# Graph-network stack on eight cores: another order of the opening loads

## The edit

The list of loads on SyncE is put in another order: the l0 pack goes ahead of the second x, the first adjT ahead of the columns and the third x, the late pack behind all of adj. A new step, second_wave, makes SyncE wait until the l0 pack has landed before it issues the third adjT and what follows. No other engine's list is touched.

```diff
--- before.py
+++ after.py
@@ -236,6 +236,10 @@
 
                 sp.wait_ge(first_fillers, 1)
 
+            def second_wave():
+
+                sp.wait_ge(l0_loaded, 16)
+
             def turn_high(k):
                 g = STEP_GROUP[k]
                 sp.wait_ge(state_hi_done, k + 1)
@@ -246,13 +250,13 @@
                 sp.wait_ge(state_ready, k + 1)
                 sp.dma_start_transpose(graphs(node_lo[g][:]), state_lo[g][:]).then_inc(lo_turned[g], 16)
 
-            load_x(0); pace_loads(); load_fold(); load_hh(); load_x(1); load_l0(); load_columns(); load_x(2); load_adjT(0)
-            load_x(3); load_late(); load_adjT(1); load_adjT(2); load_adjT(3); load_adj(0); load_adj(1); load_adj(2)
-            load_adj(3); turn_high(2); turn_low(2); turn_high(4); turn_low(4); turn_high(5); turn_low(5); turn_high(7)
-            turn_low(7); turn_high(8); turn_low(8); turn_high(9); turn_low(9); turn_high(10); turn_low(10); turn_high(11)
-            turn_low(11); turn_high(12); turn_low(12); turn_low(13); turn_high(13); turn_low(14); turn_high(14)
-            turn_high(15); turn_low(15); turn_high(16); turn_low(16); turn_high(17); turn_low(17); turn_high(18)
-            turn_low(18); turn_high(19); turn_low(19)
+            load_x(0); pace_loads(); load_fold(); load_hh(); load_l0(); load_x(1); load_adjT(0); load_columns(); load_x(2)
+            load_x(3); load_adjT(1); second_wave(); load_adjT(2); load_adjT(3); load_adj(0); load_adj(1); load_adj(2)
+            load_adj(3); load_late(); turn_high(2); turn_low(2); turn_high(4); turn_low(4); turn_high(5); turn_low(5)
+            turn_high(7); turn_low(7); turn_high(8); turn_low(8); turn_high(9); turn_low(9); turn_high(10); turn_low(10)
+            turn_high(11); turn_low(11); turn_high(12); turn_low(12); turn_low(13); turn_high(13); turn_low(14)
+            turn_high(14); turn_high(15); turn_low(15); turn_high(16); turn_low(16); turn_high(17); turn_low(17)
+            turn_high(18); turn_low(18); turn_high(19); turn_low(19)
             for p, part in enumerate(PIECES):
                 sp.wait_ge(out_done, p + 1)
                 sp.dma_start(c["out"][:, bass.ds(part[0] * P, len(part) * P)], across(out, part)).then_inc(stored, 16)
```

## The computation

```python
h = relu(layernorm(x)); x = x + L0(h)     # adj_norm @ h, concat, @ weight + bias, relu
h = relu(layernorm(x)); x = x + L1(h)     # gated GRU, 5 layers, A = (adj != 0)
h = relu(layernorm(x)); x = x + L2(h)     # normalised Laplacian, softplus
h = relu(layernorm(x)); x = x + L3(h)     # ((1 + eps) x + adj @ x) through a two-layer MLP
# L0 in full
adj_norm = adj / (sum(adj, -1, keepdims=True) + EPS)
h_neigh = einsum('bnm,bmf->bnf', adj_norm, x)
h = relu(concatenate([x, h_neigh], -1) @ weight + bias)
```

## Where the time went without the edit

| | us |
|---|---|
| time, median of 2 | 169.96 (169.27 to 170.66) |
| the profiled execution's own time | 170.83 |
| its span on the slowest core (core 2) | 169.0 |
| PE, DVE, ACT, POOL busy | 157.2, 130.8, 122.2, 99.9 |

### Its profile

How to read it: one execution, slowest core, us unless ns; L and a number is a source line. 1 busy time by engine, 2 the same in 40 slices (tenths; PEclk the granted TensorE clock), 3 DMA queues, 4 the chain that set the end, 5 groups by cost and what they waited for, 6 DMA issues and landing times.

```text
span 169.0 us, 3323 instructions; the slowest of 8 cores (164.3 to 169.0 us)
## 1 busy us (share of the span) xinstructions
PE 157.2 (93%) x1101; PEld 108.1 (64%) x1101; DVE 130.8 (77%) x424; ACT 122.2 (72%) x219; POOL 99.9 (59%) x107
## 2 busy tenths in 40 slices
PE   7949999989898999979999999999998999999992
PEld 7938999755443555445454545544763588989991
DVE  1546789988988686976697789998999999967422
ACT  3316689877899788677786777659978996888630
POOL 1208356659494976988865896856723831578200
PEclk9997599999999999999999999999999999999998
DMA  2899600000306303733315214131111000001103
GB/s 68 196 248 336 231 0 4 0 2 0 62 0 66 64 0 62 66 62 64 62 31 71 57 31 93 35 64 26 36 31 37 0 0 2 4 0 62 62 4 124
DMA packets 20592, 9.99 MB, mean 59 GB/s; under 512 B 17888, under 2 KB 18400, under 8 KB 20576
## 3 DMA queue, kind: packets, MB, share of 16 engines
q1 hardware_dynamic: 20576, 9.78, 26.0%
HBM read 4.54 MB, written 1.05 MB: 33 GB/s over the span
## 4 chain that ended last, share of the span: by engine, by line
PE 45%; DVE 12%; ACT 11%; DMA 5%; issue 4%; POOL 3%; DVEq 0%
DMA node_lo<-state_lo 5%; PE ps_Z L879 3%; PE ps_Z L881 3%; PE ps_Z L880 3%; PE ps_R L879 3%; PE ps_R L881 3%; PE ps_R L880 3%; ACT hid L721 2%; PE ps_Q L899 2%; PE ps_Q L900 2%; DVE state L502 2%; ACT L640 2%; PE ps_H L879 2%; ACT state_hi L694 1%; PE ps_H L880 1%
## 5 line engine op out<-in xcount | busy, mean ns | idle before, releaser
L274 POOL TENSOR_TENSOR norm_rstd<-norm_var,minus_half 128x4 f32<-128x4 f32 (+1 forms) x18 | 17.5, 971 | 30.3 <-DVE norm_var L360 20.4
L300 POOL TENSOR_TENSOR state_lo<-state,state_hi 128x512 f16<-128x512 f32 x20 | 23.2, 1160 | 13.9 <-ACT state_hi L694 13.1
L305 POOL TENSOR_TENSOR kept<-zgate,state 128x512 f32<-128x512 f32 x20 | 25.4, 1271 | 4.8 <-ACT zgate L709 4.7
L646 ACT ACTIVATE rows<-x,norm_shift,norm_rstd 128x128 f32<-128x128 f32 x48 | 19.8, 488 | 5.6 <-POOL norm_shift L277 5.5
L483 DVE SCALAR_TENSOR_TENSOR rgate<-ps_H,bhn,rgate 128x512 f32<-128x512 f32 x20 | 14.9, 746 | 6.5 <-ACT rgate L703 6.2
L709 ACT ACTIVATE zgate<-ps_Z,brz,gscale 128x512 f32<-128x512 f32 x20 | 15.5, 776 | 5.5 <-PE ps_Z L881 5.3
L703 ACT ACTIVATE rgate<-ps_R,brz,gscale 128x512 f32<-128x512 f32 x20 | 15.4, 771 | 4.7 <-PE ps_R L881 4.5
L477 DVE TENSOR_TENSOR agg_lo<-ps_Q,agg_hi 128x512 f16<-128x512 f32 x20 | 13.7, 685 | 3.2 <-ACT agg_hi L698 3.2
L350 DVE BATCH_NORM_STATS2 norm_stats<-x 128x6 f32<-128x128 f32 x48 | 10.5, 280 | 5.1 <-DMA x<-x_in 4.9
L698 ACT ACTIVATE agg_hi<-ps_Q 128x512 f16<-128x512 f32 x20 | 11.9, 595 | 2.3 <-PE ps_Q L900 2.3
L694 ACT ACTIVATE state_hi<-state 128x512 f16<-128x512 f32 x16 | 10.0, 627 | 4.1 <-DVE state L502 4.1
(11 more groups left out here) (314 smaller groups left out, 475.7 us busy)
## 6 DMA issues: line engine op xcount, KB each, us to landing
x<-x_in SPq DMA_DIRECT2D x4, 256.0 KB, 7.3
adjT<-adjT_in SPq DMA_DIRECT2D x4, 256.0 KB, 8.5
adj<-adj_in SPq DMA_DIRECT2D x4, 256.0 KB, 8.8
out<-hid SPq DMA_DIRECT2D x3, 256.0 KB, 2.6
fold_pack<-fold_in SPq DMA_DIRECT2D x1, 512.0 KB, 4.2
late_pack<-late_in SPq DMA_DIRECT2D x1, 448.0 KB, 8.0
node_hi<-state_hi SPq DMA_TRANSPOSE x16, 2.4
node_lo<-state_lo SPq DMA_TRANSPOSE x16, 2.5
```

The lines of the kernel that those rows point to most:

```text
L274: nc.gpsimd.tensor_tensor(at(n.rstd, part), at(n.var, part), at(minus_half, part), ALU.pow)\
L300: nc.gpsimd.tensor_tensor(state_lo[g][:], state[g][:], state_hi[g][:], ALU.subtract).then_inc(state_ready, 1)
L305: nc.gpsimd.tensor_tensor(kept[g][:], zgate[g][:], state[g][:], ALU.mult).then_inc(kept_done, 1)
L646: last = nc.scalar.activation(of(rows, b), of(x, b), ACT.Relu, bias=n.shift[:, b:b + 1], scale=n.rstd[:, b:b + 1])
```

## Timing with the edit

The edit cost 1.5% of the run time.

The changed kernel takes 172.51 us (median of 11, 171.55 to 173.51), the kernel before beside it 170.17 us (median of 10). The ratio is 1.0147, with a 95% interval of 1.0105 to 1.0188: slower by one and a half per cent. That is within 2%, but 0.9 us above the range that was given. The profiled execution took 172.61 us.

What follows compares the result with a forecast made beforehand. It took L0's spread to be bound by VectorE's statistics of the second x, not the weights. A +0.4 us delay and -0.5 us expected clock recovery came to about nothing: 169.9 us, with 167.7 to 171.6 holding 8 times in 10.

Steps and rivals of the forecast that it cites:

- the wait for the L0 weights: TensorE on core 2 idles 2.2 us until the weights land; they should land about 1 us earlier, but the spread waits later.
- an earlier own product: TensorE's 1.16 us L0 product, started at 11 instead of 12.15 us, only opens a gap in front of the spread.
- The delay of the second x: Second x behind 192 KB of weights: 0.5 to 0.8 us, taken as 0.4; the spread and everything after move by +0.4 us.
- The step that failed most: TensorE's clock in the neighbour product on cores 1 and 2: a shorter first gap keeps it full, one chance in three, -0.5 us.
- the strongest way to slower: Longer gap before the spread drops the clock on cores 4 and 6 too and deepens it on 1 and 2, at 171.8 us.
- The price of a fall: Neighbour product at a lowered clock: core 4, at mean clock 0.999, ended it 1.5 us earlier than core 2, at 0.977.
- the total of TensorE's gaps: TensorE's idle time before 13.9 us doesn't shrink; it moves behind the own product and grows by 0.4 us.
- the transfers moved to the rear: Late weights and adj are first wanted long after the loading ends near 20 us, and cost nothing.

## Looking back

### Why the prediction was wrong

The main cause, outright: the L0 weights in front of the second x make that x land later on the cores that end last. This costs in two ways that come together. TensorE, which has finished its own product early, idles in one piece until the spread of the peak, and its clock falls to 1.2 GHz for some 7 us on more cores; and on the late cores all that follows starts over 1 us later. With this exchange alone in the kernel before, the time was 173.18 us, ratio 1.0189 (1.0095 to 1.0284); with the rest of the change kept and the exchange undone it was 170.8 us, ratio 1.0023 (0.9975 to 1.007). With 40 filler matmuls in the gap of the changed kernel, which kept the clock up, the ratio was 1.0061 (1.0012 to 1.0109) in place of 1.0147 (1.0105 to 1.0188), so the fallen clock makes more than half of the loss, as far as intervals that just touch can say.

Point by point:

- That the wait for the L0 weights isn't the last one ahead of the spread, and that an earlier own product only opens a gap behind itself, was right. The weights landed 2.8 us earlier on core 2, not 1 us, and its own product started at 10.68 instead of 12.15 us; the spread came no earlier but 1.4 us later, at 15.00.
- The delay of the second x, the term that was added to the time, was mis-sized: 0.4 us was said, taken below the 0.5 to 0.8 us that its own sum gave because transfers in flight share the engines. It measured 1.2 us on core 1 (11.56 to 12.75) and 1.4 us on core 2 (11.22 to 12.62). About 0.5 us of that is the issue slot alone, 4.04 to 4.52 us, which the sum left out; the rest, put down to service behind the weights, wasn't measured apart. On core 2, whose clock had fallen before as well, this delay makes up most of the 1.8 us that its span grew. The delay belongs to some cores: core 6 had 0.1 us of it, and on core 4 the second x came earlier (11.17 to 9.61).
- In the Trainium skill, "DMA: Bandwidth & Descriptors", section "Queues, rings and completion order", each DMA engine is said to consume the descriptors of a queue in ring order. The trace agrees: on core 2 the pack issued first, at 4.04 us, landed 5.3 us later, at 9.3 us, and the statistics of the x issued behind it, at 4.52 us, waited for it until 12.62 us.
- The step that failed most is the clock. It was put as a chance of one in three that cores 1 and 2 recover, worth -0.5 us on average, with a fall on further cores only as the strongest way to slower, at 171.8 us. No recovery came, and the further fall was the rule. Counting as fallen the cores with a mean clock of 0.983 or less over the executions compared, each with eight cores, the kernel before had 16 in 21 executions (0.8 each), the changed kernel 35 in 11 (3.2 each), and the kernel with the exchange alone 11 in 3. Before, 8 of 21 executions had no such core; after, none of 11. The slowest core was such a core in 12 of 21 before and in 11 of 11 after.
- Which cores fall changes from execution to execution, and cores 1 and 2 were taken as fixed from one profile. The 8 executions before without a fallen core had a median of 169.6 us, so even a full recovery could gain only about 0.5 us on 170.1.
- More falls are not all. The 13 executions of the kernel before that had a fallen core had a median of 170.8 us, and the changed kernel's 172.6. Its fallen cores had spans of 169.9 us on average against 168.8 before (169.3 with four longer executions, of 171.6 to 173.0 us, counted in); the cores with a clock above 0.99 took no longer, 165.9 against 166.1.
- The price of a fall was also set too low: 1.5 us, read from cores 2 and 4 of one execution. Two cores whose spread started at the same 15.00 us, one with fillers in its gap and one without, had spans 3.1 us apart (167.7 and 170.8).
- That the total of TensorE's gaps doesn't shrink, but moves and grows, was said, and then used only as a brake on the gain. It was the argument for a loss. On core 6 the spread came at the same time before and after (13.90 and 13.99 us), but gaps of 0.96 and 0.66 us with the own product between them had become one of 2.44 us behind it; its clock fell from 0.999 to 0.980 and its span grew by 2.1 us. Here the fall came without a later spread. The exchange doesn't explain all of that longer gap, as TensorE's step ahead of the own product also came 1.1 us sooner, with no load ahead of it moved.
- The clock doesn't fall only behind a wait for the peak. With VectorE's steps of the peak put ahead of the statistics of the second x, in the changed kernel, the spread was early, a gap of some 3.1 us lay ahead of the second turn instead, all eight cores of the profiled execution fell to a clock of 0.98 or less, and the kernel took 173.86 us, ratio 1.0211 (1.0135 to 1.0287). As the second turn came late there too, this run doesn't say how the loss divides.
- In the Trainium skill, "TensorE: Matmul & The Clock Gate", section "What's actually happening", the clock has two levels and follows how busy TensorE has been recently. The trace agrees: on core 2 of the changed kernel the clock was 1.00 in the stretch from 12 to 14 us, in which TensorE did nothing, and 0.50 in the one from 16 to 18 us, behind it.
- That the transfers moved to the rear (the late pack and adj) cost nothing was right as far as could be measured: they, the first adjT forward and SyncE's wait for the L0 weights together gave the ratio of 1.0023 above. The wait hardly held SyncE: the first adj was issued from 10.41 us on before and from 10.47 us on after, on core 2.

What stays open: with fillers in the gap no core had a clock under 0.987, yet the kernel took 171.41 us, 0.6% over the kernel before. The spread was later there on every core, from the late x and the fillers together; they weren't told apart. Whether a late second x is enough with a late own product wasn't settled either, since with the second and third x exchanged the own product came early as well. With the exchange undone, one core (5) had its second x late (11.95 us) and its own product late (12.85 us), behind a gap of 2.45 us, and kept a clock of 0.998; that is one core in one execution.

### What to carry to other kernels

Before one load is put ahead of another, look at which of the two the last wait in the stage hangs on; here the earlier start of a step whose successor waits for the other load only turned two short gaps into one long one. In a stage where TensorE already idles for about 2 us and some cores show a fallen clock, count the cores and executions that fall, not the mean wait: the slowest of eight cores sets the time. Fillers in a gap that can't be closed kept the clock here, at a price on the cores that had no gap; splitting it with real work that is ready wasn't tried. The granted clock of the stretch behind the gap tells whether it was enough.

### What was not expected of the hardware

The same opening differs from core to core in one execution: before, the statistics of the second x started between 9.18 us (core 7) and 11.56 us (core 1), with this load issued at 4.04 us on all of them. The loads pass through a stretch of low rate that isn't at the same time on all cores: by stretches of 1 us, core 2 got 80 and 99 GB/s from 8 to 10 us, where core 0 got 294 and 337, and core 0 got 170 and 142 GB/s from 10 to 12 us.

The longest gap alone doesn't tell whether the clock falls. Two gaps of 0.96 and 0.66 us with 1.16 us of work between them left it at full on core 6 before, and one of 2.44 us on the same core after did not. But with the exchange undone, core 5 kept it behind a gap of 2.45 us. With the exchange alone, core 3 lost it behind shorter ones, of 0.45, 0.21 and 0.75 us with work between them, and its second turn took 1.09 us against 0.66 at full clock:

```profile
10.62 1.13 PE L794 MATMUL ps_T<-l_pack,rowsT 128*128 128x128 f32 x8 [0.45 <-ACT rowsT L672]
11.96 0.35 PE L833 MATMUL ps_R<-bound,ones_row 1*128 1x1 f32 x2 [0.21 <-DVE bound L438]
...
14.14 1.16 PE L867 MATMUL ps_Q<-ones,adjT 128*128 128x1 f32 x8 [0.75 <-DMA adjT<-adjT_in]
15.16 1.09 PE L789 MATMUL ps_H<-ident,rows 128*128 128x128 f32 x4
```
